# Recommendation tower on eight cores: pair weights summed by adding DMAs of GpSimd, twelve one-hot slots, and turns and gathers placed anew

**Profile.** One profiled execution on the slowest core, in us unless ns is written; L12 is line 12 of the kernel. 1 busy time (PEld: TensorE's weight loads), 2 busy tenths in 40 slices (PEclk: granted clock), 3 DMA queues, 4 the chain that ended last, 5 costly groups with the idle time before them and its releaser, 6 DMA issues.

```text
span 118.1 us, 3492 instructions; the slowest of 8 cores (112.9 to 118.1 us)
## 1 busy us (share of the span) xinstructions
PE 99.9 (85%) x1502; PEld 57.5 (49%) x1502; DVE 89.3 (76%) x92; ACT 67.6 (57%) x84; POOL 49.3 (42%) x44
## 2 busy tenths in 40 slices
PE   0049895965899869998799899997999999999992
PEld 0025453633556435555356555663656556565560
DVE  0677699499997994999849999599878999764000
ACT  0693898759598876947555534153538644331522
POOL 0071457357787474775566777683000000000000
PEclk9999999999999999999999999999999999999999
DMA  3899999999999999940001000001000000000000
GB/s 79 182 208 280 323 299 340 296 303 312 322 324 329 302 301 319 311 126 12 11 6 16 6 8 14 11 11 17 0 0 6 0 6 0 0 6 0 0 6 0
DMA packets 7408, 15.03 MB, mean 127 GB/s; under 512 B 1985, under 2 KB 3042, under 8 KB 7394
## 3 DMA queue, kind: packets, MB, share of 16 engines
q1 hardware_dynamic: 6112, 14.16, 39.2%
q0 software_dynamic: 1280, 0.66, 3.4%
q10 hardware_dynamic: 2, 0.00, 0.0%
HBM read 14.81 MB, written 0.00 MB: 125 GB/s over the span
## 4 chain that ended last, share of the span: by engine, by line
PE 66%; DMA 14%; DVE 8%; issue 5%; ACT 4%; DVEq 0%; ACTq 0%
PE p_y L558 19%; PE p_z L579 16%; PE p_x L519 14%; DMA rows<-table_in,idx 12%; PE p_d L589 8%; DVE prod L398 4%; PE p_y L618 3%; DMA hot_s<-hot_in 3%; DVE s_s L303 3%; PE p_d L519 2%; DVE hot L380 2%; PE p_x L539 2%; ACT L429 1%; ACT hot L429 1%; ACT hot L431 1%
## 5 line engine op out<-in xcount | busy, mean ns | idle before, releaser
L366 POOL DMA_INDIRECT rows<-table_in,idx x40 | 49.1, 1227 | 32.1 <-PE p_x L519 11.7
L452 ACT ACTIVATE y_half<-p_y 128x1024 f32<-128x1024 f32 x25 | 25.6, 1023 | 29.8 <-PE p_y L558 29.3
L398 DVE TENSOR_TENSOR prod<-p_y,x_s 128x1024 f32<-128x1024 f32 x25 | 30.6, 1223 | 11.8 <-PE p_y L558 10.6
L558 PE MATMUL p_y<-x_s,s_s 32*128 32x256 f32 x420 | 30.8, 400 | 2.2 <-ACT x_s L438 1.1
L403 DVE TENSOR_TENSOR prod<-y_half,x_s 128x1024 f32<-128x1024 f32 x25 | 30.4, 1216 | 0.0
L519 PE MATMUL p_x<-hot,tab_s 128*32 128x256 f32 x304 | 21.8, 422 | 9.3 <-ACT hot L431 7.5
L380 DVE TENSOR_SCALAR hot<-hot_s,iota_s 128x1024 f32<-128x1024 int16 x34 | 23.9, 753 | 5.9 <-DMA iota_s<-iota_in 4.0
L579 PE MATMUL p_z<-prod,sel_s 128*32 128x256 f32 x400 | 27.0, 383 | 1.4 <-PE p_x L519 1.2
L558 PEld LDWEIGHTS p_y<-x_s,s_s 32*128 32x128 f32 x420 | 20.1, 184 | 13.5 <-issue 7.9
L519 PEld LDWEIGHTS p_x<-hot,tab_s 128*32 128x32 f32 x304 | 10.2, 120 | 19.0 <-issue 15.3
L579 PEld LDWEIGHTS p_z<-prod,sel_s 128*32 128x32 f32 x400 | 11.7, 109 | 12.0 <-issue 6.5
(11 more groups left out here) (18 smaller groups left out, 17.7 us busy)
## 6 DMA issues: line engine op xcount, KB each, us to landing
tab_s<-tab_in SPq DMA_DIRECT2D x3, 640.0 KB
w_s<-w_in SPq DMA_DIRECT2D x7, 256.0 KB
hot_s<-hot_in SPq DMA_DIRECT2D x5, 256.0 KB, 4.7
s_s<-w_in SPq DMA_DIRECT2D x1, 704.0 KB
wt_s<-wt_in SPq DMA_DIRECT2D x1, 704.0 KB
s_s<-w_in SPq DMA_DIRECT2D x2, 320.0 KB
wt_s<-wt_in SPq DMA_DIRECT2D x2, 320.0 KB
rows<-table_in,idx POOLq DMA_INDIRECT x40
```

The lines of the kernel that those rows point to most:

```text
L366: pool.indirect_dma_start(out=rows[:, n, t, f * D:(f + 1) * D], out_offset=None, in_=tables[ORDER[FC * c + f]], in_offset=bass.IndirectOff ...
L398: nc.vector.tensor_tensor(prod[:, n % PROD_SLOTS, 0:2, :, :], p_y[:, 0:2, :, :], x_of(n, 0), ALU.mult).then_inc(first_half, 1)
L452: nc.scalar.activation(y_half[:, n % Y_SLOTS, :, :, :], p_y[:, 2:FC, :, :], ACT.Copy).then_inc(y_taken, 1)
L558: last = nc.tensor.matmul(p_y[:, b, i, :], s_s[D * q:D * q + D, S_AT[u] + part, :], x_s[D * q:D * q + D, x_slot(chunk), :], start=part == ...
```

**Starting point.**

| | before |
|---|---|
| time, median of 3 runs | 120.04 us (119.81 to 120.39) |
| time of the profiled execution | 119.92 us |
| its span, slowest core | 118.1 us (cores: 112.9 to 118.1) |
| PE (TensorE) busy | 99.9 us, 85% |
| DVE (VectorE) busy | 89.3 us, 76% |
| ACT (ScalarE) busy | 67.6 us, 57% |
| POOL (GpSimd) busy | 49.3 us, 42% |
| DMA packets | 7408, 15.03 MB |

**Task.**

```
e = stack([tbl_f[ids[:, f]] for f in range(40)], axis=1)     # 2048 x 40 x 32; tables of 1000 to 125000 rows
S = W + swapaxes(W, 1, 2)                                     # 780 pairs of fields, each 32 x 32
z[b, p] = e[b, i_p] . S[p] . e[b, j_p]                        # one number for each pair
h = relu(concat([z, dense_ctx]) @ W_top1 + b_top1)            # 796 -> 512
h = relu(h @ W_top2 + b_top2)                                 # 512 -> 256
y = h @ W_top3                                                # 256 -> 1
```

**Change tried.** VectorE keeps the sums of pieces 0 and 1 (tiles 0 to 9). For tiles 10 to 54, now four pieces, SyncE loads only W, and GpSimd adds the transposed copy from HBM onto it in SBUF by four DMAs with an add, in the same queue as the gathers; each waits for its W piece and for a condition of its own. The conditions of the 44 DMAs of GpSimd are new. The one-hot buffer has twelve slots instead of eight, ScalarE makes other turns than before (turn 0 is now VectorE's), 31 turns instead of 26 are made ahead of step 0, and step 0 uses 11 turns instead of 5. SyncE loads the fourth and fifth table earlier against the pieces. Some of layer 1 moves to later steps.

```
-HOT_SLOTS = 8
+HOT_SLOTS = 12
-ACT_TURNS = (0, 6, 11, 14, 18, 24, 27, 31, 39, 40, 43, 44)
-MAKE_AT = [-1 x26, 0, 0, 0, 0, 0, 1, 0, 1, 1, 2, 2, 3, 4, 2, 3, 5, 6, 5, 7, 7]
-PICK_AT = [-1 x21, 0, 0, 0, 0, 0, 1, 2, 2, 2, 2, 2, 2, 3, 3, 3, 4, 5, 5, 6, 6, 7, 7, 7, 8, 8]
+ACT_TURNS = (2, 10, 13, 17, 18, 23, 32, 33, 34, 40, 43, 45)
+MAKE_AT = [-1 x31, 0, 0, 0, 1, 2, 2, 2, 2, 3, 3, 5, 6, 5, 7, 7]
+PICK_AT = [-1 x21, 0 x11, 1, 2, 2, 2, 3, 3, 5, 5, 6, 6, 7, 7, 8, 8]
...
-PIECE_ENDS = (5, 10, 14, 21, 27, 36, 44, SU)
+PIECE_ENDS = (5, 10, 21, 36, 50, SU)
+BY_VECTOR = 2
...
-OUT_BEFORE = {12: 0, 24: 1}
-SUM_BEFORE = {13: 0, 25: 1}
-SUM_AT = {2: 2, 3: 3, 7: 4, 9: 5, 11: 6, 14: 7}
+OUT_BEFORE = {17: 0, 19: 1}
+SUM_BEFORE = {17: 0, 25: 1}
+SUM_AT = {}
-GATHER_AFTER = (... 40 conditions ...)
+ADD_BEFORE = {(1, 1, 0): 2, (2, 0, 0): 3, (3, 0, 0): 4, (4, 1, 0): 5}
+POOL_AFTER = (('turn', 0), ('turn', 2), ('turn', 6), ('turn', 8), ('turn', 12), ('turn', 15), ('turn', 16), ('turn', 18),
+                ('turn', 19), ('turn', 21), ('turn', 23), ('turn', 26), ('turn', 28), ('turn', 32), ('turn', 33), ('turn', 33),
+                ('ready', 3), ('turn', 34), ('turn', 36), ('ready', 4), ('turn', 38), ('ready', 5), ('reduced', 4), ('turn', 39),
+                ('reduced', 5), ('turn', 42), ('reduced', 6), ('turn', 44), ('ready', 9), ('turn', 46), ('reduced', 8), ('reduced', 9),
+                ('ready', 11), ('reduced', 10), ('ready', 12), ('reduced', 11), ('ready', 13), ('reduced', 12), ('reduced', 13), ('ready', 15),
+                ('reduced', 14), ('ready', 16), ('reduced', 15), ('ready', 17))
-L1_LATE = [4, 2, 1, 2, 2, 1]
+L1_LATE = [4, 1, 6, 2, 4, 19]
...
                 sp.dma_start(s_s[:, PIECE[k], :], w[:, PIECE[k], :]).then_inc(s_loaded[k], 16)
-                sp.dma_start(wt_s[:, PIECE[k], :], wt[:, PIECE[k], :]).then_inc(s_loaded[k], 16)
+                if k < BY_VECTOR:
+                    sp.dma_start(wt_s[:, PIECE[k], :], wt[:, PIECE[k], :]).then_inc(s_loaded[k], 16)
...
+            load_picked(3)
             load_piece(2)
-            load_picked(3)
+            load_picked(4)
             load_piece(3)
-            load_picked(4)
...
+            def add_wt(k):
+                pool.wait_ge(s_loaded[k], 16)
+                pool.dma_start(s_s[:, PIECE[k], :], wt[:, PIECE[k], :], accum_op=ALU.add).then_inc(s_summed[k], 16)
...
+                        if (n, f, t) in ADD_BEFORE:
+                            wait_turn(job)
+                            add_wt(ADD_BEFORE[n, f, t])
+                            job += 1
+                        wait_turn(job)
...
-                    t.wait_ge(s_summed[k], 1)
+                    t.wait_ge(s_summed[k], 1 if k < BY_VECTOR else 16)
```

More of the change, by code:

```diff
@@ L56 @@
 TURNS = [(j, t) for j in range(NPICK) for t in range(TILES[j])]
-HOT_SLOTS = 8
+HOT_SLOTS = 12
 EARLY = 3
-ACT_TURNS = (0, 6, 11, 14, 18, 24, 27, 31, 39, 40, 43, 44)
[L63 to L66, removed]
+ACT_TURNS = (2, 10, 13, 17, 18, 23, 32, 33, 34, 40, 43, 45)
+MAKE_AT = [-1, -1, -1, -1, -1, -1, -1, -1, -1, -1, -1, -1, -1, -1, -1, -1, -1, -1, -1, -1, -1, -1, -1, -1, -1, -1, -1, -1, -1, -1, -1, 0, 0, 0, 1, 2, 2, 2, 2, 3, 3, 5, 6, 5, 7, 7]
+PICK_AT = [-1, -1, -1, -1, -1, -1, -1, -1, -1, -1, -1, -1, -1, -1, -1, -1, -1, -1, -1, -1, -1, 0, 0, 0, 0, 0, 0, 0, 0, 0, 0, 0, 1, 2, 2, 2, 3, 3, 5, 5, 6, 6, 7, 7, 8, 8]
 assert all(a <= b for a, b in zip(MAKE_AT, PICK_AT))
@@ L236, in build @@
         s_s = sb("s_s", [P, SU, P], F32)
-        wt_s = sb("wt_s", [P, SU, P], F32)
+        wt_s = sb("wt_s", [P, PIECE_ENDS[BY_VECTOR - 1], P], F32)
         idx = sb("idx", [P, NGATH * T * FC], I32)
@@ L329, in _ @@
             sp.dma_start(sel_s[:, :, :], sel).then_inc(sel_ready, 16)
+            load_picked(3)
             load_piece(2)
-            load_picked(3)
+            load_picked(4)
             load_piece(3)
-            load_picked(4)
             sp.dma_start(w1_s[:, 0, :], w1[:, 0, :]).then_inc(w1_loaded[0], 16)
+            sp.dma_start(w1_s[:, 1, :], w1[:, 1, :]).then_inc(w1_loaded[1], 16)
             load_piece(4)
-            sp.dma_start(w1_s[:, 1, :], w1[:, 1, :]).then_inc(w1_loaded[1], 16)
+            sp.dma_start(w1_s[:, 2, :], w1[:, 2, :]).then_inc(w1_loaded[2], 16)
             load_piece(5)
-            sp.dma_start(w1_s[:, 2, :], w1[:, 2, :]).then_inc(w1_loaded[2], 16)
-            load_piece(6)
             sp.dma_start(w1_s[:, 3, :], w1[:, 3, :]).then_inc(w1_loaded[3], 16)
-            load_piece(7)
             sp.dma_start(w1_s[:, 4, :], w1[:, 4, :]).then_inc(w1_loaded[4], 16)
@@ L353, in _, with wait_turn @@
         def _(pool):
+            def wait_turn(job):
+                after, count = POOL_AFTER[job]
+                if count and after == "turn":
+                    pool.wait_ge(hot_used, count)
+                elif count and after == "ready":
+                    pool.wait_ge(y_ready, count)
+                elif count:
+                    pool.wait_ge(reduced, count)
+            def add_wt(k):
+                pool.wait_ge(s_loaded[k], 16)
+                pool.dma_start(s_s[:, PIECE[k], :], wt[:, PIECE[k], :], accum_op=ALU.add).then_inc(s_summed[k], 16)
             pool.wait_ge(ids_ready, 16)
+            job = 0
             for n, c in enumerate(GATHERED):
```

**Predicted.** TensorE was taken to bound the kernel, with only its gaps to win: 1.5 + 0.5 + 1.0 + 1.3 = 4.3 us off 120.04, giving 115.7 us, range 113.2 to 118.9.

**After the run.** Run time went up by 1.6%.

The changed kernel took 121.97 us (median of 4 runs, 121.33 to 122.97) against 119.93 us of the kernel before in the same comparison: a ratio of 1.0155, 95% interval 1.0084 to 1.0226. It is slower by about 1.5%. The forecast was 115.7 us. On another chip, further down, the ratio was 1.0045 (1.0005 to 1.0086). The ratios leave out executions in which one die ran visibly slower than the other at a lower clock, or which lay over 1.5% above the fastest, and so do not always equal the quotient of the medians.

A forecast was written before the change was run, and what follows sets the result against it.

The forecast's parts named there:

- TensorE does the same after the change: Whole kernel: TensorE, busy 7.3 us or more per 10 us after the first stretch, keeps its work; only gaps can be won.
- TensorE starts 1.5 us sooner: Kernel start: turn 0 goes to VectorE, so TensorE waits only for first tables, at about 5.5 to 6 us; 1.5 us.
- VectorE's six sums and the gaps, some 2.8 us: After TensorE's start: less waiting for a VectorE turn 0.5 us, gaps from 10 to 30 us 1.0, six sums dropped 1.3.
- 0.5 us for a turn: TensorE's 1.5 us wait for a VectorE turn shrinks, as twelve slots let turns be made further ahead; 0.5 us counted.
- 1.0 us for the gaps from 10 to 30 us: TensorE's 4.5 us idle there shrinks by 1 us, with more turns in step 0 and 2.95 MB off SyncE's stream.
- 1.3 us for the sums: VectorE loses six of eight sums, about 7 us of work; 1.3 us gained, mostly behind two sums in the chain.
- the transfer of 7.45 us: Table rows' transfer under a full DMA load, taken as part cause of TensorE's idle from 10 to 30 us.
- the adding DMAs cost some tenths: GpSimd's queue: adding DMAs' own duration should not show; their traffic may cost some tenths of a microsecond.
- The way to 122 us that the forecast named: Adding DMAs run far below plain-copy rate, gathers land late, three chunks each stall TensorE by 2 us: 122 us.

**Why the prediction was wrong.**

The forecast was 115.7 us, 4.3 us less, with a range of 113.2 to 118.9; the measured time was 121.97 us, 2 us more. The chance given to slower was 0.08.

**The main cause: GpSimd's transfers delay TensorE on one die, and the forecast had no term for it.** The forecast held that TensorE does the same after the change, so that only its gaps change, and it read this from one core's profile for all eight. On one die of each of the four chips used, the readers of a step's products in `p_y`, both idle, start 0.3 to 2.7 us after the end of the matmuls that the profile models. Call this a late hand-over: TensorE's signal to them comes late. In the slowest core it summed to 1.8 us before the change and 5.6 us after it, in the slowest of the four executions. With all 40 gathers and the four adding DMAs left out and TensorE's work unchanged (half of its chunks held zeros), it is gone in every core, the dies take 112.8 and 112.6 us, and the time is 116.1 us, where the changed kernel took 120.55 us on the same chip. It does not need the adding DMAs: with them alone left out the two worst cores still had 4.5 and 4.7 us of it, and the time was 121.0 us.

It falls on steps that overlap gathers called back to back (108 of 259 such steps on that die over nine traces of kernels with gathers, 22 of 357 with single ones, none of 284 without). The change did not make more such steps, 53 against 51 in two traces of each kernel; more of them are late, 24 against 10. When more gathers were called in pairs, the sum over the die's four cores was 16.1 us against 10.1 and 11.6 of the changed kernel, in an execution 2 us slower than its median, while the ratio of the time, 1.0075, lies between the changed kernel's 1.0045 and 1.0155. These are different chips, so that spacing counts for the time is not shown. Through what path GpSimd's transfers delay TensorE on one die alone is not shown by any row and stays open, and so does why the changed kernel meets more of it. The kernel before was not run with GpSimd idle, so how much of its own 120 us is lost in this way was not measured.

**The second missing term: the clock.** After a gap of TensorE its granted clock falls to the lower level. The changed kernel had falls of 3.4 us in three cores, the slowest among them, and of 10.2 us in one; the kernel before had one of 3.4 us in all, not in its slowest core. Core 6 had no late hand-over and lost to its fall of 10.2 us: it took 118.3 us, cores 4 and 5 of its die without a fall 112.8 and 113.1 us. Which cores the two terms strike differs from run to run, and the slowest counts: the best core of the changed kernel took 112.8 us, the slowest 121.0.

**The step "TensorE starts 1.5 us sooner": missed, its worth was nothing.** It started at 5.3 to 6.3 us instead of 7.3 to 7.6, as said, and then waited for tables in a full DMA stream. Step 0 began at 20.2 to 22.6 us (before: 19.6 to 21.7). With turn 0 given back to ScalarE step 0 began at 19.9 to 20.9 us. The early start may even cost: over the ten profiled kernels a fall of the clock between 12 and 20 us stands in 11 of 48 cores with it and in none of 32 without.

**The step "VectorE's six sums and the gaps, some 2.8 us": near in size in cores left alone, by another share.** This step is the sum of 0.5 us for a turn, 1.0 us for the gaps from 10 to 30 us and 1.3 us for the sums. On the die without late hand-overs the median core went from 115.4 to 113.4 us with both kernels on one chip, that is 2.0 us, and by 2.8 us on another chip with turn 0 made by ScalarE. The sums have no part of it by themselves: VectorE's busy time fell by 6.1 us, but with the sums given to the adding DMAs and the turns and gathers placed as before, that die took 116.0 us against 115.7. The gain came when turns and gathers were placed anew as well; the new placing with the sums left to VectorE was not run. The gaps from 10 to 30 us shrank from 4.5 to 3.5 us in the slowest core, as forecast. But the transfer of 7.45 us that the forecast read for them began at 35.84 us and belongs to a later transposition.

Core 0 shows where the time moved: from the start of step 3 to that of step 24 it took 62.0 us instead of 68.6, of which three turns placed ahead are about 1.6 us; ahead of step 3 it lost 3.6 us (38.0 instead of 34.4 us), to those turns and to waits of 1.0 and 0.6 us for turns 34 and 35. At the tail two more groups of layer 1 cost 0.8 us.

**The step "the adding DMAs cost some tenths": not contradicted.** Without them the kernel took 121.01 us, and one that has them and differs besides in the maker of two turns 121.41 us; the runs scatter by more. Nor did their own duration show. The last packets of the four landed at 37.2, 49.0, 62.9 and 78.5 us in the slowest core, ahead of the steps that read their pieces (44.5 us for the first, 61.7 for the second, 83.5 for the third, 103.2 for the fourth). The way to 122 us that the forecast named, slow adds and late gathers, gives nearly the right number by a mechanism that did not happen: no transposition of the slowest core waited for a gather.

**The new places of turns and gathers are a gain.** With both put back, and the adding DMAs kept, the kernel took 1.0322 of the kernel before on the same chip; the one with the new places and turn 0 on ScalarE took 1.0123.

**What to carry to other kernels.**

Look at the spans of all cores before a sum is made from one of them: a gain of 2.0 us in the good cores is worth nothing if the time is set by cores that are held up by something else, and the range must hold what those cores may lose. Before work is moved to GpSimd's queue, try the kernel with that queue idle; here that one run (116.1 us instead of 120.55) shows what the queue costs, more than the change could bring. An engine that is started earlier, ahead of data that comes no sooner, has only moved its wait.

**What the runs showed of the hardware that was not expected.**

- With transfers of GpSimd under way, TensorE's signals that a step is done came up to 2.7 us behind the modelled end of its matmuls on the cores of one die, on four chips (die 0, 1, 0, 0), and never on the other die, nor with GpSimd idle. TensorE's rows end on time in the profile; the readers' start and the semaphore events show it. In the slowest core 18 of TensorE's 103 signals on record were over 0.5 us late, and none of VectorE's.
- A DMA that adds in SBUF moved 7680 bytes a packet in 0.60 us, against 0.38 us for plain loads of that size, and 4.7 us of GpSimd made the descriptors for 45 tiles.
- A fall of TensorE's clock of 3.4 us cost a core about 2 us: on one chip core 4 of the kernel before took 116.2 to 117.7 us with one and 113.7 to 115.7 without.
